# Attention scores of key tiles 1 to 3 as differences added to the scores in PSUM, with GpSimd's order changed

**Profiler page.** How to read it: one execution, slowest core, us unless ns; L and a number is a source line. 1 busy time by engine, 2 the same in 40 slices (tenths; PEclk the granted TensorE clock), 3 DMA queues, 4 the chain that set the end, 5 groups by cost and what they waited for, 6 DMA issues and landing times.

```text
span 1080.3 us, 19776 instructions
## 1 busy us (share of the span) xinstructions
PE 1019.4 (94%) x6349; PEld 600.1 (56%) x6349; DVE 714.6 (66%) x1295; ACT 596.8 (55%) x945; POOL 711.1 (66%) x510
## 2 busy tenths in 40 slices
PE   4799999999999999999999999999999999987885
PEld 3455555555555555555555555555555554467885
DVE  4766666666767686667666776667666877347764
ACT  5356555566556645665566555665556445545553
POOL 5556655686677657775578558855766577646654
PEclk9699999999999999999999999999999999999998
DMA  5234345443455345434553354444544442265672
GB/s 152 78 95 124 104 141 139 120 142 108 140 170 173 94 122 158 134 116 120 148 158 100 112 161 137 120 120 142 151 126 133 121 120 54 81 200 170 204 208 84
DMA packets 116971, 142.51 MB, mean 132 GB/s; under 512 B 40182, under 2 KB 92154, under 8 KB 116872
## 3 DMA queue, kind: packets, MB, share of 16 engines
q1 hardware_dynamic: 113576, 132.79, 43.1%
q0 software_dynamic: 3296, 8.46, 2.1%
HBM read 44.56 MB, written 63.52 MB: 100 GB/s over the span
## 4 chain that ended last, share of the span: by engine, by line
PE 72%; POOL 8%; issue 5%; ACT 5%; SPq 3%; DMA 3%; DVE 3%; POOLq 0%; DVEq 0%
PE bank L1259 19%; PE st_ps L1242 9%; PE bank L1284 6%; PE bank L1274 5%; PE mx_ps L1219 5%; PE st_ps L1244 5%; PE st_ps L1246 5%; PE st_ps L1248 5%; PE bank L1184 3%; PE bank L1186 2%; POOL rows L606 2%; PE bank L1185 2%; POOL qk L560 2%; PE bank L1210 2%; ACT probs L752 2%
## 5 line engine op out<-in xcount | busy, mean ns | idle before, releaser
L950 DVE TENSOR_REDUCE mxp<-mx_ps 128x2 fp32r<-128x1024 f32 x254 | 310.7, 1223 | 249.5 <-PE mx_ps L1219 248.7
L565 POOL TENSOR_TENSOR psums<-probs 128x1024 f32<-128x1024 f32 x128 | 309.3, 2416 | 193.8 <-PE bank L1274 171.8
L752 ACT ACTIVATE probs<-st_ps 128x1024 f32<-128x1024 f32 x256 | 261.8, 1023 | 283.6 <-PE st_ps L1248 283.5
L1259 PE MATMUL bank<-probs,vals 128*64 128x512 f32 x1024 | 248.4, 606 | 0.0
L560 POOL TENSOR_TENSOR qk<-rope_c,rope_w 128x1024 f32<-128x1024 f32 x64 | 153.0, 2390 | 16.5 <-DMA rope_w<-rope_s 15.1
L1242 PE MATMUL st_ps<-qk_hi,qk_lo 64*128 64x512 f32 x512 | 128.3, 496 | 8.6 <-ACT probs L752 8.5
L1242 PEld LDWEIGHTS st_ps<-qk_hi,qk_lo 64*128 64x128 f32 x512 | 47.9, 183 | 141.1 <-issue 126.8
L1259 PEld LDWEIGHTS bank<-probs,vals 128*64 128x64 f32 x1024 | 62.2, 136 | 112.5 <-issue 108.0
L572 POOL TENSOR_TENSOR onorm<-osb,rden 128x512 f32<-128x512 f32 x63 | 83.2, 1320 | 54.9 <-PE bank L1284 54.9
L1219 PE MATMUL mx_ps<-qk_hi 64*128 64x512 f32 x508 | 104.3, 404 | 9.3 <-ACT qk_hi L740 6.3
L936 DVE TENSOR_TENSOR rope_s<-bank,cs 128x512 f32<-128x512 f32 x126 | 86.4, 685 | 30.4 <-PE bank L1186 27.2
(11 more groups left out here) (192 smaller groups left out, 1466.6 us busy)
## 6 DMA issues: line engine op xcount, KB each, us to landing
rows<-fill SPq DMA_DIRECT2D x271, 194.0 KB, 2.7
rope_w<-rope_s SPq DMA_DIRECT2D x256, 128.0 KB, 2.3
rden<-rden_row SPq DMA_DIRECT2D x126, 128.0 KB, 2.9
vals<-in_w1x SPq DMA_DIRECT2D x39, 259.0 KB, 3.1
rows_in<-rows SPq DMA_DIRECT2D x39, 194.0 KB, 2.9
xraw<-in_x SPq DMA_DIRECT2D x8, 256.0 KB, 3.3
xq<-in_x SPq DMA_DIRECT2D x8, 256.0 KB, 3.3
w2s<-in_w2t SPq DMA_DIRECT2D x8, 256.0 KB, 3.2
```

The lines of the kernel that those rows point to most:

```text
L565: g.tensor_tensor(psums[:, half, :, :], probs[:, n % 2, 2 * half, :, :], probs[:, n % 2, 2 * half + 1, :, :], ALU.add).then_inc(pool_sum, 1)
L752: a.activation(probs[:, n % 2, kt, :, :], st_ps[:, :, :], ACT.Exp, scale=SCALE).then_inc(exp_done, 1)
L950: v.tensor_reduce(mxp[:, j % 2, qt, 0:P:DH], ps[:, :, :], AX.X, ALU.max).then_inc(max_read, 1)
L1259: ins = t_.matmul(o_ps[halves(h), :], vals[:, b % 2, kt, c0:c0 + DH], probs[:, n % 2, kt, h, :], start=(kt == 0), stop=(kt == KT - 1))
```

**Starting point.**

- time, median of 3 runs: 1080.58 us (1077.81 to 1081.43)
- the profiled execution: 1082.07 us, span of its trace 1080.3 us
- TensorE matmul (PE) busy: 1019.4 us, 94%
- TensorE weight load (PEld) busy: 600.1 us, 56%
- VectorE (DVE) busy: 714.6 us, 66%
- GpSimd (POOL) busy: 711.1 us, 66%
- ScalarE (ACT) busy: 596.8 us, 55%

**Computes.**

```python
q, k, v = jnp.split(xn @ w_qkv, 3, axis=-1)          # 16 heads of 64, rotated (all but head 0)
dots = jnp.einsum('bhqd,bhkd->bhqk', q, k) * SCALE
attn = jax.nn.softmax(dots, axis=-1)
out = jnp.einsum('bhqk,bhkd->bhqd', attn, v)          # then @ w_out, residual, layernorm
assign = jnp.argmax(x @ centroids.T, axis=1)          # then one of 8 experts for each token
```

**Modification.** The product with `negm` is made for key tile 0 alone, and made first. For key tiles 1 to 3 the kernel keeps what is in `st_ps` and adds the product of the queries with the difference between this tile's keys and the last tile's. GpSimd makes the differences of a pair (`differ`, 128x384, a tile `dk` of its own), ScalarE rounds them over the keys in `qk_hi` once the maxima of the pair have been multiplied (`round_dk`), and VectorE makes the rest in two instructions, of 640 and 384 columns, instead of one of 1024. In GpSimd's order of a pair the differences stand ahead of the first `add_probs`; the scatter stands behind `add_rope` and is spread over two pairs; `rstd_s` and `low_x` are moved behind `add_rope` too, the latter by one pair. `xst` shares the memory of `asb`, with a wait for it.

```diff
+        dk = at("dk", [P, 2, N - P])
-        xst = at("xst", [P, N])
+        xst = asb[:, :, :].rearrange("p t d -> p (t d)")
...
+            def differ(j):
+                pool.wait_ge(rope_added, j + 1)
+                ge(pool, lo_done, j - 1)
+                g.tensor_tensor(dk[:, j % 2, :], qk[:, j % 2, 1, P:N], qk[:, j % 2, 1, 0:N - P], ALU.subtract).then_inc(dk_left, 1)
...
-            def scatter(b):
+            def scatter(b, tiles=range(KT)):
...
-                for t in range(KT):
+                for t in tiles:
...
             add_rope(1)
+            differ(0)
             low_x(1)
             low_weights(2)
             low_weights(3)
+            differ(1)
             add_rope(2)
...
                     normalise(n - 3)
-                if q == 3 and 0 <= b and b + 2 < B:
+                if 0 <= n + 2 < PAIRS:
+                    differ(n + 2)
+                if q == 3 and b + 2 < B:
                     rstd_x(b + 2)
-                if q == 4 and 0 <= b - 1 < B:
+                if q == 4 and 0 <= b - 1:
                     rstd_a(b - 1)
-                if q == 5 and 0 <= b + 2 < B and b + 2 >= 1:
-                    low_x(b + 2)
-                if 0 <= n < PAIRS:
-                    add_probs(n, 0)
-                if q == 2 and 0 <= b - 2 < B:
-                    scatter(b - 2)
-                if q == 5 and 0 <= b - 1 < B:
-                    rstd_s(b - 1)
+                add_probs(n, 0)
                 if 0 <= n + LEAD < PAIRS:
                     add_rope(n + LEAD)
-                if q == 4 and 0 <= b - 1 < B:
+                if q in (1, 2) and 0 <= b - 2:
+                    scatter(b - 2, (0, 1) if q == 1 else (2, 3))
+                if q == 4 and 0 <= b - 1:
                     add_x1(b - 1)
+                if q == 5 and 0 <= b - 1:
+                    rstd_s(b - 1)
+                if q == 6 and b + 2 < B:
+                    low_x(b + 2)
...
+            def round_dk(j):
+                act.wait_ge(dk_left, j + 1)
+                act.wait_ge(max_mm, 4 * j + 4)
+                a.activation(qk_hi[:, j % 3, 1, P:N], dk[:, j % 2, :], ACT.Copy).then_inc(dk_done, 1)
...
                 act.wait_ge(out_mm, NP * (b + 1))
+                ge(act, aff_mm, b)
...
             copy_v(7)
+            round_dk(0)
...
                     high_x(b + 2)
+                if 0 <= n + 1 < PAIRS:
+                    round_dk(n + 1)
                 if 0 <= n + 2 < PAIRS:
                     round_qk(n + 2)
...
             def low_qk(j):
-                dve.wait_ge(hi_done, j + 1)
+                dve.wait_ge(dk_done, j + 1)
                 ge(dve, st_mm, 4 * (j - 1))
-                v.tensor_tensor(qk_lo[:, j % 2, :, :], qk[:, j % 2, :, :], qk_hi[:, j % 3, :, :].bitcast(F32),
+                flat = [a.rearrange("p t n -> p (t n)")[:, 0:N + P] for a in (qk_lo[:, j % 2], qk[:, j % 2], qk_hi[:, j % 3])]
+                v.tensor_tensor(flat[0], flat[1], flat[2].bitcast(F32), ALU.subtract)
+                v.tensor_tensor(qk_lo[:, j % 2, 1, P:N], dk[:, j % 2, :], qk_hi[:, j % 3, 1, P:N].bitcast(F32),
                                 ALU.subtract).then_inc(lo_done, 1)
...
+                if kt == 0:
+                    for h in range(2):
+                        t_.matmul(st_ps[:, h, :], ones_r[halves(h), :], negm[halves(h), n % 2, :], start=True, stop=False)
                 for h in range(2):
-                    t_.matmul(st_ps[:, h, :], lo[halves(h), 1, ks], hi[halves(h), 0, :], start=True, stop=False)
+                    t_.matmul(st_ps[:, h, :], lo[halves(h), 1, ks], hi[halves(h), 0, :], start=False, stop=False, skip_group_check=kt > 0)
                 for h in range(2):
-                    t_.matmul(st_ps[:, h, :], hi[halves(h), 1, ks], lo[halves(h), 0, :], start=False, stop=False)
+                    t_.matmul(st_ps[:, h, :], hi[halves(h), 1, ks], lo[halves(h), 0, :], start=False, stop=False, skip_group_check=kt > 0)
                 for h in range(2):
-                    t_.matmul(st_ps[:, h, :], hi[halves(h), 1, ks], hi[halves(h), 0, :], start=False, stop=False)
-                for h in range(2):
-                    ins = t_.matmul(st_ps[:, h, :], ones_r[halves(h), :], negm[halves(h), n % 2, :], start=False, stop=True)
+                    ins = t_.matmul(st_ps[:, h, :], hi[halves(h), 1, ks], hi[halves(h), 0, :], start=False, stop=True, skip_group_check=kt > 0)
                 ins.then_inc(st_mm, 1)
```

More of the change, by code:

```diff
@@ L269, in sandwich_program @@
         hi_done = sem("hi_done")
+        dk_left = sem("dk_left")
+        dk_done = sem("dk_done")
         lo_done = sem("lo_done")
```

**Estimate beforehand.** TensorE was taken to set the pace in the pairs: 44 us saved by 192 products gone, less 2 us for the first pair and 2 to 3 us for layernorm pairs, left about 40 us: 1040 us, between 1034 and 1052 us.

**After the run.** Faster: a run takes 0.73% less time than it did.

The changed kernel takes 1071.7 us (median; 1070.52 to 1073.5) against 1081.01 us before: a ratio of 0.9927, 95% interval 0.9907 to 0.9948. It is faster by 0.7%; 40 us were forecast and 9.3 came.

A forecast was written before the change was run, and what follows sets the result against it.

The forecast's parts named there:

- 192 products with the negated maximum at 0.23 us: TensorE's chain: three key tiles of four lose this product, 0.23 us for two heads; 44 us, or 0.69 us a pair.
- the added work on GpSimd, ScalarE and VectorE: Beside TensorE: GpSimd's subtraction, ScalarE's rounding and VectorE's second instruction were to run in those engines' idle time.
- GpSimd's subtraction: GpSimd's added subtraction of 384 columns: about 1.0 us a pair, standing where GpSimd idles 3.2 us a pair.
- its waits for the denominators and the attention's output: GpSimd's idle time, 3.2 us a pair, mostly for the denominators' product, was to take in the added subtraction.
- the way to a slower kernel: GpSimd's 3.2 us waits stay behind the added 1.0 us; pairs some 0.3 us longer, about 1100 us; chance of slower 0.03.
- The deductions for the layernorm pairs and the start: Taken back: 2 us for the later first pair, waiting for differences; 2 to 3 us for layernorm pairs, whose slack shrinks.
- VectorE's second instruction costs some half microsecond: ScalarE's rounding and VectorE's second instruction: some half microsecond a pair, on engines with about 6 and 4 us of slack.

**Why the forecast of 40 us was wrong.**

The forecast was 1040 us, 40 us faster: 192 products with the negated maximum at 0.23 us make 44 us, less 4 to 5 us for the start and for pairs with layernorm steps, since the added work on GpSimd, ScalarE and VectorE would vanish in their slack. Measured were 1071.7 us against 1081.01.

**The main cause.** The change makes VectorE's subtraction for `qk_lo` in two instructions, of 640 and 384 columns, where it was one of 1024. Both engines read two operands from SBUF, and an instruction of one holds up the other's. In 12 of the 64 pairs GpSimd's `add_probs` (2.4 us) got in between the two halves, and the second half took 2.75 us instead of 0.55. The maxima behind them came late, and TensorE waited for them for 25.4 us in all; the kernel with one added wait, which lets GpSimd's first add of a pair begin only behind the second half, has 5.3 us of that wait and takes 1046.75 us. So the hold-up cost some 25 us of the 31 us that were missing. The split alone, put into the kernel before without any differences, makes it slower by 17 us, 1096.72 against 1079.28 us.

The Trainium skill, "SBUF — State Buffer", section "Who interferes with whom", says that a VectorE instruction with two SBUF inputs contends with a GpSimd instruction that reads SBUF. The Trainium skill, the same page, section "Summary: rules for kernel authors", says that the second of the two to issue is blocked until the first finishes. The trace agrees: the held second half ended 0.4 us after the add in the pairs looked at, and where VectorE's second half had begun first, it was GpSimd's add that grew, from 2.39 to 2.58 us or, with the halves swapped, to 2.84 us.

**What was right.** Taking a product out of TensorE's order saves its 0.23 us in the chain: quiet pairs went from 13.93 to 13.23 us, 0.70 us, where the sum had 0.69. GpSimd's subtraction cost 1.02 us, as estimated (1.0 us), and its waits for the denominators and the attention's output did shrink, from 3.2 to 2.2 us a pair between 300 and 716 us: the way to a slower kernel, in which they would not, did not come about. The deductions for the layernorm pairs and the start were of the right kind: with the hold-up taken away the gain was 32.5 us by the medians, and 35.5 us between the two executions that were traced. In these two traces 60 pairs gave 37.8 us where 0.70 us each would be 42, and the pairs that take the statistics of the attention's output save 0.25 us instead of 0.70; the first rotation in the loop comes 1.1 us later and the end behind the pairs is 1.2 us longer, which takes 2.3 us back. There is some luck in this: the fourth pairs from the third sequence on, where the scatter had stood ahead of the rotation, save 1.3 us, more than the products can give.

**The step that failed** is the sentence that VectorE's second instruction costs some half microsecond on an engine with about 4 us of slack in a pair. It counted slack as a sum over the pair. VectorE did have it, but not at that place: the subtraction stands in front of the maximum that TensorE asks for next, and in the sixth pairs statistics stand between the two and come late as well. And it took the price from the instruction alone, 0.55 us, without asking what GpSimd runs at that time. The trace before gave a warning: there the add is released 0.98 to 1.15 us after the subtraction of 1.19 us begins in most pairs, so that the two touch, and in the sixth pair of most sequences the subtraction already took 1.7 us behind GpSimd's `low_x`. One long instruction cost the add 0.06 us in the second pairs and 0.4 us in the sixth; two short ones let it in. A second pair of the kernel before (VectorE, then GpSimd):

```profile
286.49 1.19 DVE L942 TENSOR_TENSOR qk_lo<-qk,qk_hi 128x1024 fp32r<-128x1024 f32 x1
...
287.48 2.45 POOL L565 TENSOR_TENSOR psums<-probs 128x1024 f32<-128x1024 f32 x1 [4.25 <-PE bank L1274]
```

But these times were not the ones that counted, for the change moved them: in the changed kernel the add comes after 0.91 us in most pairs (1.15 before) and after 0.66 us in the second pairs (0.99 before), and only so does it come ahead of the second pairs' change-over at 0.70 us. With the split alone, where it came after 0.84 us or later, no second pair was held up. In the sixth pairs the first half is itself held up, to 1.33 us, by GpSimd's subtraction for the differences (by `low_x` with the split alone), so that the add comes ahead of the change-over there too.

**A second part of this loss** lies in TensorE's clock. Six of the held-up pairs are the sixth of their sequence, and in each TensorE stood without work for 2.3 us. In four of them the granted clock was 0.57 to 0.69 over the next 4 us, a mix of its two levels, and the eight products there took 2.6 to 3.4 us instead of 1.94; these pairs took 17.4 to 17.5 us. In the other two, after the same wait, the clock stayed at 1.00, and they took 15.8 us; with the added wait all six took 13.6 us. By this difference the clock cost an estimated 6.5 us (4 times 1.63) of the 25; why it fell in four and not in two was not tried.

**The order of the routing** was left out of the sum. With the old order and the differences kept the kernel took 1075.18 us, with the new order 1071.7: by the ratios (0.9956, 0.9942 to 0.997, and 0.9927, 0.9907 to 0.9948) it gave some 3 us, with intervals that overlap slightly. It gave this although it also moved `low_x` away from in front of the add in the sixth pairs, where `low_x` had kept the hold-up of the second half to 1.64 us.

**What to carry to other kernels.**

When one instruction of VectorE with two SBUF operands is cut in two, look in the trace for what GpSimd has ready at the cut: the price can be nearly a whole GpSimd instruction, here 2.2 us more for 0.55 us of work. Work the times out as they will be after the change: here it moved the add by 0.24 to 0.33 us, and that brought it to the cut in the second pairs. Such a hold-up shows as a long instruction and not as idle time, so compare the longest instance of a line with its median before trusting the mean. Slack counts only in front of the next thing that the slowest engine asks for; a wait that lets the less urgent engine go second can be worth more than it costs (25 us here, with GpSimd's add begun 1.0 us later in the pair shown).

**What the runs showed of the hardware.**

A held-up instruction counts as busy: VectorE's 384 columns range from 0.54 to 2.77 us over the changed kernel, with a median of 0.55. The row gives least, median and longest in ns, and no idle time:

```profile
L965 DVE TENSOR_TENSOR qk_lo<-dk,qk_hi x64: 543/552/2767, 34.3 to 925.3; 128x384 fp32r<-128x384 f32 x64
```

The same was seen on a tiny instruction that has one operand in SBUF, a cast of 128x4 beside GpSimd's add (VectorE, then GpSimd, of the changed kernel). It took 2.08 to 2.10 us in the five of eight instances that the add overlaps, and 0.17 us in the other three; why this one waits too was not tried:

```profile
504.19 2.09 DVE L1006 CAST pay<-token 128x4 uint32<-128x4 f32 x1
...
503.87 2.38 POOL L574 TENSOR_TENSOR psums<-probs 128x1024 f32<-128x1024 f32 x1
```
